# A new order of the pieces on each engine, and of their PSUM banks, in a four-layer transformer kernel

**Trace summary.** The page is one execution under the profiler, slowest core; times in us unless marked ns, Lnnn a source line. Parts: engine busy times, 40 slices in busy tenths (PEclk is TensorE's granted clock), DMA queues, the critical chain, the costliest instruction groups (busy, mean ns, idle before and its releaser), DMA issues.

```text
span 353.9 us, 10632 instructions; the slowest of 8 cores (349.5 to 353.9 us)
## 1 busy us (share of the span) xinstructions
PE 309.8 (88%) x4352; PEld 236.5 (67%) x4352; DVE 259.1 (73%) x606; ACT 219.1 (62%) x516; POOL 92.2 (26%) x116
## 2 busy tenths in 40 slices
PE   2599999998989998978999999898898777877995
PEld 1388889787756785766866776676675545655784
DVE  2023376878789898995778985869999999998511
ACT  2524464556755658669895666875986354832891
POOL 4721000220463028002356116103204442320110
PEclk9999999999999999999999999999999899998999
DMA  6840250144003000000200000000000000000001
GB/s 138 249 155 0 20 141 0 53 85 141 10 22 110 9 3 3 2 3 9 77 9 18 4 17 2 3 2 9 9 2 10 18 6 13 2 9 2 4 15 45
DMA packets 9823, 12.63 MB, mean 36 GB/s; under 512 B 1688, under 2 KB 7856, under 8 KB 9776
## 3 DMA queue, kind: packets, MB, share of 16 engines
q1 hardware_dynamic: 9776, 11.96, 12.3%
HBM read 9.84 MB, written 0.54 MB: 29 GB/s over the span
## 4 chain that ended last, share of the span: by engine, by line
PE 53%; DVE 26%; ACT 11%; issue 3%; DMA 2%; POOL 2%; SPq 2%; DVEq 0%; POOLq 0%
PE pair L707 10%; PE pair L730 9%; PE pair L773 6%; DVE mx L980 6%; DVE wide L982 6%; PE pair L758 5%; PE pair L787 3%; PE pair L792 3%; ACT wide L908 3%; DMA w0h<-in_hidden_dram 2%; DVE stats L829 2%; PE pair L803 2%; PE pair L807 2%; DVE x L1012 2%; PE pair L868 2%
## 5 line engine op out<-in xcount | busy, mean ns | idle before, releaser
L954 POOL TENSOR_SCALAR km<-kT,konst 128x256 f32<-128x256 f32 x48 | 44.0, 928 | 138.4 <-ACT kT L817 55.2
L908 ACT ACTIVATE wide<-pair 128x1024 f32<-128x1024 f32 x48 | 48.6, 1023 | 30.0 <-PE pair L773 29.7
L773 PE MATMUL pair<-konst,wide 128*128 128x128 f32 x384 | 51.4, 280 | 4.4 <-DVE wide L982 4.1
L773 PEld LDWEIGHTS pair<-konst,wide 128*128 128x128 f32 x384 | 43.4, 143 | 15.4 <-DVE wide L982 7.8
L980 DVE TENSOR_REDUCE mx<-pair 128x16 f32<-128x1024 f32 x40 | 48.6, 1216 | 4.7 <-PE pair L758 4.4
L982 DVE TENSOR_TENSOR wide<-pair,mx 128x1024 f32<-128x1024 f32 x40 | 49.0, 1225 | 1.4
L858 POOL TENSOR_SCALAR wide<-x,mv,rstd 128x128 f32<-128x128 f32 x32 | 25.7, 810 | 73.5 <-ACT rstd L841 73.4
L878 ACT ACTIVATE xn<-pair,table 128x64 f32<-128x64 f32 x112 | 35.8, 406 | 10.5 <-PE pair L868 10.4
L758 PE MATMUL pair<-km,qT 32*64 32x256 f32 x768 | 31.2, 400 | 3.5 <-ACT wide L1364 0.8
L1012 DVE TENSOR_TENSOR x<-pair,x 128x256 f32<-128x256 f32 x40 | 16.8, 420 | 23.5 <-PE pair L803 10.3
L787 PE MATMUL pair<-wide,vb 128*32 128x64 f32 x1536 | 26.4, 220 | 3.4 <-ACT wide L908 2.3
(11 more groups left out here) (145 smaller groups left out, 574.5 us busy)
## 6 DMA issues: line engine op xcount, KB each, us to landing
layer<-in_layer_dram SPq DMA_DIRECT2D x3, 896.0 KB, 7.1
layer<-in_layer_dram SPq DMA_DIRECT2D x3, 512.0 KB, 4.9
km<-kT SPq DMA_DIRECT2D x48, 32.0 KB, 1.8
w0h<-in_hidden_dram SPq DMA_DIRECT2D x3, 450.0 KB, 8.8
wide<-probs_by_expert SPq DMA_DIRECT2D x4, 256.0 KB, 4.1
x<-in_x_dram SPq DMA_DIRECT2D x4, 128.0 KB, 5.1
ctx<-in_ctx_dram SPq DMA_DIRECT2D x4, 128.0 KB, 7.3
wide<-probs_by_expert SPq DMA_DIRECT2D x4, 128.0 KB, 4.1
```

The source lines that it names most:

```text
L773: ins = pe.transpose(b[:, t:t + 128], G.ss[:, 2 * c + rr, a:a + 128], ident)
L908: act.activation(G.pT[:, :, 4 * c:4 * c + 4, :].rearrange("k p h q -> k p (h q)"), two_banks(name)[:].rearrange("k (p n) -> k p n", p=2), ...
L954: pool.tensor_scalar(G.km[:, j, :], G.kT[:], konst[:, K_OWN + j:K_OWN + j + 1], None, ALU.mult)\
```

**Old kernel.**

- time, median of 3 runs: 356.45 us (354.12 to 356.48)
- profiled execution, span of its slowest core: 353.9 us (cores 349.5 to 353.9)
- TensorE matmul busy: 309.8 us, 88%
- VectorE busy: 259.1 us, 73%
- ScalarE busy: 219.1 us, 62%
- GpSimd busy: 92.2 us, 26%
- chain that ended last: TensorE 53%, VectorE 26%, ScalarE 11%, issue 3%
- mean granted TensorE clock: 0.990 to 0.998 of full speed

**Computes.**

```python
# layer 0
q, k, v = nx @ Wq, context @ Wk, context @ Wv
weights = softmax(einsum('bth,bph->btp', q, k) * H ** -0.5)
combined = concatenate([nx, einsum('btp,bph->bth', weights, v), cond])
probs = softmax(combined @ router_W + router_b)
h = silu(einsum('btc,ecr->bter', combined, e_w1) + e_b1)
routed = sum((einsum('bter,erh->bteh', h, e_w2) + e_b2) * probs[..., None], axis=-2)
g = sigmoid(silu(combined @ gate_w1 + gate_b1) @ gate_w2 + gate_b2)
x = x + g * (routed @ out_w + out_b)
# layer 1 (2 and 3 alike; layer 3 turns q and k by rotary angles)
xm1 = _ln(x) * (1 + scale_sa) + shift_sa
q, k, v = split(xm1 @ qkv_w + qkv_b)
x = x + gate_sa * (attention(q, k, v) @ sa_proj_w + sa_proj_b)
qc, kc, vc = _ln(x) @ q_w + q_b, *split(context @ kv_w + kv_b)
x = x + attention(qc, kc, vc, mask) @ ca_proj_w + ca_proj_b
xm3 = _ln(x) * (1 + scale_ff) + shift_ff
x = x + gate_ff * (gelu(xm3 @ fc1_w + fc1_b) @ fc2_w + fc2_b)
```

**Modification.** The instructions of the pieces stay. Three things change: all numbers in `PLACES`; the cost constants and the hops between engines with which `Timetable` keeps its clock, taken from a trace; and a new term in that clock, which adds 0.095 us where TensorE goes from one layout of its array to another. The diff, cut to its core (of `PLACES` some kinds are shown):

```diff
-PE_MM, PE_TURN, PE_SCORES, PE_MIX = 0.45, 0.12, 1.07, 1.915
-ACT_256, ACT_BIAS, ACT_SBUF, ACT_1024, ACT_VALUES, ACT_MODULATE, ACT_TABLE = 0.275, 0.365, 0.46, 0.915, 0.75, 1.17, 1.3
-POOL_ADD = 0.75
-DVE_256, DVE_PTR, DVE_1024, DVE_SMALL, DVE_STATS, DVE_APPLY, DVE_ROTARY = 0.345, 0.4, 1.2, 0.16, 0.615, 0.515, 1.6
-HOP, TO_PE_HOP, PE_HOP, SAME_HOP = 0.12, 0.16, 0.2, 0.1
+PE_MM, PE_TURN, PE_SCORES, PE_MIX, PE_REGRID = 0.432, 0.1095, 0.96, 1.72, 0.095
+ACT_256, ACT_BIAS, ACT_1024, ACT_VALUES, ACT_MODULATE, ACT_TABLE = 0.27, 0.36, 0.91, 0.785, 1.165, 1.28
+POOL_ADD, POOL_APPLY, POOL_KEY, POOL_ZERO = 0.7, 1.55, 0.91, 2.4
+DVE_256, DVE_PTR, DVE_1024, DVE_SMALL, DVE_STATS, DVE_APPLY, DVE_ROTARY, DVE_MASKED = 0.336, 0.393, 1.2, 0.16, 0.62, 0.517, 1.755, 3.72
+LATER = {"pe": {"pe": 0.0, "act": 0.2, "dve": 0.205, "pool": 0.25, "sp": 0.2},
...
-    "k0": "24 20 58 64",
-    "s0": "52 35 78 75",
-    "route p": "28",
-    "rexp0": "96 84 198 162",
-    "silu0": "120 132 204 215",
-    "silu1": "113 123 219 201",
-    "silu3": "118 148 250 203",
-    "h01m": "454 471 553 530",
-    "h11m": "466 469 556 532",
-    "h12m": "740 755 840 825",
-    "h02m": "742 757 847 823",
-    "x3": "1072 1052 1066 1062",
+    "k0": "14 24 72 69",
+    "s0": "35 36 104 101",
+    "route p": "52",
+    "rexp0": "106 94 172 176",
+    "silu0": "98 96 190 199",
+    "silu1": "100 142 205 189",
+    "silu3": "149 154 242 221",
+    "h11m": "432 497 595 509",
+    "h01m": "433 500 601 505",
+    "h02m": "714 775 861 818",
+    "h12m": "715 780 855 822",
+    "x3": "1054 1063 1072 1069",
...
             for a in p.after:
-                start = max(start, ends[a][1] + self.hop(ends[a][0], p.engine))
+                start = max(start, ends[a][1] + LATER[ends[a][0]][p.engine])
...
             for b in banks:
-                start = max(start, bank_free[b] + (TO_PE_HOP if holder[b] else 0.0))
+                start = max(start, bank_free[b] + (BANK_HOP if holder[b] else 0.0))
             if p.table is not None and p.table != table:
                 start += ACT_TABLE
                 table = p.table
+            if p.engine == "pe" and p.grid != grid:
+                start += PE_REGRID
+                grid = p.grid
...
-                put(G, "ap" + tag, "pool", 2 * 0.45, lambda pool: pool_apply(pool, G, tag), "rstd" + tag)
+                put(G, "ap" + tag, "pool", POOL_APPLY, lambda pool: pool_apply(pool, G, tag), "rstd" + tag)
...
-            put(G, "kp" + tag, "pool", 2 * 0.7, lambda pool: pool_keys(pool, G, tag), "kT" + tag, *last[-1:])
+            put(G, "kp" + tag, "pool", 2 * POOL_KEY, lambda pool: pool_keys(pool, G, tag), "kT" + tag, *last[-1:])
```

More of the change, by code:

```diff
@@ L35 @@
     "load cols": "3",
-    "zero": "49 8 141 4",
+    "st0": "4 20 44 71",
     "load cond": "5",
[L38 to L49, removed]
-    "k0": "24 20 58 64",
[L51 to L54, removed]
@@ L111 @@
[L111 to L127, removed]
@@ L338 @@
-    "f03m": "1044 1040 1057 1041",
-    "h03m": "1070 1049 1064 1059",
-    "h13m": "1069 1050 1063 1058",
-    "y3m": "1071 1051 1065 1060",
-    "x3": "1072 1052 1066 1062",
-    "store": "1073 1053 1067 1068",
+    "rstd0": "6 21 55 76",
+    "zero": "7 31 9 77",
+    "load cT0": "8",
+    "fold k p": "10",
+    "load x1": "11",
+    "fold k": "12",
+    "ap0": "13 22 63 79",
+    "k0": "14 24 72 69",
+    "load cT1": "15",
+    "load ctx0": "16",
+    "load fold v": "17",
+    "load h1": "18",
@@ new lines @@
+    "kT0": "19 30 74 83",
+    "nT0": "23 27 86 85",
+    "load x2": "25",
+    "xn0": "26 32 102 97",
+    "load ctx1": "28",
+    "load h2": "29",
+    "pairs": "33",
+    "load h0": "34",
+    "s0": "35 36 104 101",
+    "sub0": "38 37 105 110",
+    "exp0": "42 39 107 114",
+    "load g2": "40",
+    "probs0": "45 41 112 117",
+    "silu cond": "43",
+    "half": "46",
+    "fold v p1": "47",
+    "fold v p0": "48",
+    "turn0": "49 50 123 126",
+    "fold v": "51",
+    "route p": "52",
+    "pd0": "59 53 124 143",
@@ new lines @@
+    "load wo": "54",
+    "evid0": "61 56 134 145",
+    "load fold e": "57",
+    "load cT23": "58",
+    "tab0 p": "60",
+    "ev0": "62 65 138 158",
+    "fold e p1": "64",
+    "load x3": "66",
+    "fold e p0": "67",
+    "lg0": "89 68 144 163",
+    "route": "70",
+    "rsub0": "99 73 162 175",
+    "h1": "75 108 182 167",
+    "load ctx2": "78",
+    "h0": "80 84 164 171",
+    "load ctx3": "81",
+    "tab0": "82",
+    "pre0": "88 87 181 184",
+    "h2": "90 115 224 186",
+    "load L1a": "91",
@@ new lines @@
+    "fold e": "92",
+    "pre1": "93 125 200 180",
+    "rexp0": "106 94 172 176",
+    "tab1 p": "95",
+    "silu0": "98 96 190 199",
+    "silu1": "100 142 205 189",
+    "load mask": "103",
+    "pre2": "109 119 231 209",
+    "route0": "111 120 196 183",
+    "g0": "128 113 218 215",
+    "pen": "132 116 118 185",
+    "tab1": "121",
+    "tr0": "122 141 204 192",
+    "h3": "130 127 223 193",
+    "silu2": "129 148 237 222",
+    "pr0": "131 150 216 195",
+    "tanh0": "135 133 236 235",
+    "load L1b": "136",
@@ new lines @@
+    "e0": "137 146 241 228",
+    "gate0": "139 156 251 240",
+    "e1": "140 161 248 226",
+    "pre3": "147 151 232 213",
+    "silu3": "149 154 242 221",
+    "e2": "152 170 260 239",
+    "spread0": "153 160 249 208",
+    "r0": "155 169 250 233",
+    "r1": "157 179 262 234",
+    "r2": "159 187 269 243",
+    "gt0": "165 198 271 247",
+    "bk0": "166 201 276 252",
+    "x0": "168 214 282 255",
+    "st1a": "173 219 293 256",
+    "rstd1a": "174 227 309 264",
+    "ap1a": "177 229 317 268",
@@ new lines @@
+    "nT1a": "178 230 325 270",
+    "xn1a": "188 238 331 274",
+    "k1s": "191 244 340 280",
+    "kT1s": "194 245 345 289",
+    "q1s": "197 253 339 277",
+    "load L2a": "202",
+    "km1s": "203 259 350 290",
+    "v1s": "206 263 398 320",
+    "qT1s": "207 261 348 278",
+    "kp1s": "210 258 351 294",
+    "sa1s": "211 265 354 300",
+    "s1s": "212 266 355 306",
+    "vb1s": "217 272 399 323",
+    "sub11s": "220 281 374 307",
+    "sub01s": "225 286 365 324",
+    "turn01s": "246 296 392 332",
@@ new lines @@
+    "exp01s": "254 301 396 333",
+    "turn11s": "257 287 403 334",
+    "exp11s": "267 297 406 335",
+    "mix1s": "273 308 415 353",
+    "rec1s": "275 312 420 358",
+    "passed p": "279",
+    "k1x": "283 295 380 360",
+    "oT1s": "284 319 423 359",
+    "p1s": "285 327 429 367",
+    "passed": "288",
+    "kT1x": "291 298 385 368",
+    "gt1s": "292 330 438 371",
+    "bk1s": "299 344 444 375",
+    "x1s": "302 352 449 384",
+    "st1b": "303 361 453 386",
+    "km1x": "304 337 431 407",
@@ new lines @@
+    "rstd1b": "305 366 458 393",
+    "rows0 p": "310",
+    "rows2 p": "311",
+    "ap1b": "313 369 460 395",
+    "nT1b": "314 376 462 402",
+    "rows0": "315",
+    "kp1x": "316 342 413 370",
+    "rows2": "318",
+    "xn1b": "321 379 471 404",
+    "q1x": "322 382 474 408",
+    "qT1x": "326 387 478 412",
+    "sa1x": "328 388 485 417",
+    "s1x": "329 391 487 419",
+    "v1x": "336 405 448 357",
+    "vb1x": "338 411 454 394",
+    "sub01x": "341 397 499 430",
+    "b1x": "343 381 506 445",
@@ new lines @@
+    "turn01x": "346 414 502 440",
+    "exp01x": "347 416 511 443",
+    "sub11x": "349 410 501 426",
+    "turn11x": "356 421 518 434",
+    "exp11x": "362 424 523 435",
+    "load L2b": "363",
+    "rows1 p": "364",
+    "mix1x": "372 428 524 451",
+    "rows1": "373",
+    "rec1x": "377 439 530 461",
+    "oT1x": "378 442 537 466",
+    "p1x": "383 450 541 472",
+    "x1x": "389 463 547 476",
+    "st1m": "390 464 548 479",
+    "load L3a": "400",
+    "rstd1m": "401 468 549 480",
+    "ap1m": "409 469 559 484",
@@ new lines @@
+    "nT1m": "418 475 563 488",
+    "xn1m": "422 486 567 490",
+    "f11m": "425 491 585 503",
+    "f01m": "427 494 592 496",
+    "h11m": "432 497 595 509",
+    "h01m": "433 500 601 505",
+    "y1m": "436 512 603 519",
+    "gt1m": "437 514 608 533",
+    "st2c": "441 483 598 507",
+    "bk1": "446 520 615 538",
+    "rstd2c": "447 516 617 517",
+    "x1": "452 527 616 554",
+    "tab2 p": "455",
+    "st2a": "456 531 620 558",
+    "load L3b": "457",
+    "rstd2a": "459 532 622 560",
+    "ap2a": "465 539 623 564",
@@ new lines @@
+    "tab2": "467",
+    "nT2a": "470 542 631 569",
+    "xn2a": "473 546 634 571",
+    "ap2c": "477 525 618 535",
+    "k2s": "481 551 635 577",
+    "kT2s": "482 553 640 583",
+    "v2s": "489 579 659 619",
+    "nT2c": "492 540 647 545",
+    "vb2s": "493 593 670 628",
+    "xn2c": "495 578 654 555",
+    "q2s": "498 552 637 584",
+    "km2s": "504 562 650 591",
+    "qT2s": "508 565 644 587",
+    "kp2s": "510 566 649 589",
+    "sa2s": "513 574 656 596",
+    "s2s": "515 576 657 597",
+    "sub12s": "521 580 665 599",
@@ new lines @@
+    "turn12s": "522 602 683 609",
+    "sub02s": "526 590 664 613",
+    "turn02s": "528 610 672 625",
+    "exp12s": "529 606 689 612",
+    "k2x": "534 662 688 604",
+    "exp02s": "536 614 678 630",
```

(167 more changed lines are left out.)

272 lines of the change are left out of this document (9 added, 263 removed).

**Effect.** The edit saved 4.5% of the run time.

The changed kernel takes 339.81 us (338.50 to 340.68, 4 runs); the kernel before took 355.87 us beside it (354.12 to 356.48, 4 runs). The ratio is 0.955, with a 95% interval of 0.951 to 0.960: 16 us, or 4.5%, faster.

The account below looks back on a forecast made before the run. TensorE, busy 309.8 of 353.9 us, was taken to bound the kernel. From 356.45 us, 5.5 (middle idle time) and 1.5 (start) came off and 1 (table loads) was added: 350.5 us, between 343 and 357.5 us.

Parts of the forecast that it names:

- What bounds the kernel: Whole kernel: TensorE, busy 309.8 of 353.9 us, keeps its 4352 matmuls; only its 44.1 us of idle time can shrink.
- How much of the idle time comes back: TensorE from 60 to 330 us: about a fifth of its 27.9 us idle time is recovered, 5.5 us.
- Which costs misled the order before: GpSimd's normalization apply: planned at 0.9 us, takes 1.6; TensorE waits 6.2 us in five waits for its tile.
- The start: First 20 us: scores of groups 0 and 1 ahead of the routing products fill 1.5 of 10.9 us idle.
- ScalarE's tables: ScalarE: table changes go from 18 to about 26, 1.28 us each, 10 us more; 1 us reaches TensorE.
- The other side: Whole kernel: small plan errors and two added table loads win nothing and add 2.5 us: 359 us; slower by over 1%, 0.13.

**Why the prediction was wrong.**

The forecast was 350.5 us, between 343 and 357.5 us; 339.8 us was measured. The direction was right, the size was not.

**What bounds the kernel.** It was said that TensorE's work stays and that only its idle time, 44.1 of 353.9 us, can shrink. That held in the main: idle time fell to 31.4 us, 12.7 of the 15.0 us between the two profiled spans (the other 2.3 us are less busy time), and over seven orders of the same pieces TensorE's busy time stayed between 305.3 and 309.8 us while its idle time went from 47.8 down to 29.2 us and the time from 358.5 down to 337.0 us.

**How much of the idle time comes back: the step that failed.** One fifth of the 27.9 us in which TensorE stood still between 60 and 330 us was to be recovered, 5.5 us, and nothing of the 5 us that came after. That share was a guess with no row behind it. Between 60 and 330 us 8.1 us came back (27.92 to 19.86), 6.3 of them before 260 us, and 1.7 us after 330 us. So 9.8 us stand against 5.5. The forecast took the waits singly, each as a slip of one piece that a better place mends. But the order moves all groups against each other: VectorE worked 179.2 us instead of 164.9 us between 60 and 260 us, which left less of its work for the end, and the chain that ended last ran through VectorE for 15% of the span instead of 26%. How much of the idle time this shift alone gives back wasn't measured by itself.

**Which costs misled the order before.** The forecast named GpSimd's normalization, planned with 0.9 us and measured with 1.6. The waits for it did fall from 6.2 to 0.5 us. But it is a small part of the gain. A local search, which moved pieces in the order and asked the kernel's own clock for the planned span, gave an order for only GpSimd's costs corrected that took 348.1 us, hardly less than one with none corrected (348.8 us); with all of them corrected the same search gave 337.0 us. Which of the others weighs most was not tried on the chip. The kernel plans its banks with a clock of its own; by that clock with the corrected costs, setting one group of costs back to its old value and keeping order and banks changes the planned span as follows (us; the third column is the order searched with the old costs down to the changed kernel's planned span). This is planned, not measured:

```
costs set back                      before  the change  searched, old costs
TensorE, preparation of weights      -3.1      -3.3        -7.0
TensorE, change of array layout      -3.6      -1.2        -2.6
VectorE                              -2.1      -1.5        -2.1
GpSimd                               -1.0       0.0        -2.2
TensorE, products of the layers      +6.4      +9.6        +6.9
```

By this plan GpSimd is one part among several, about 1 us in the order before and nothing in the change's. The 7.0 us in the third column hang on the banks: with those that the corrected costs choose for the same order they are 3.0 us, much as in the other two. So the plan doesn't say which cost misled the search.

**The start.** 1.5 us was to come from the first 20 us, as the scores of groups 0 and 1 move ahead of the routing products, which had waited for their load; 2.9 us came. In the changed kernel these scores run at 11.1 us and the routing products, without a wait, at 16.4 us; before, the routing products waited for 1.7 us, and the first scores ran at 19.5 us. The same mechanism, and about twice as large.

**ScalarE's tables.** About 26 loads of a function table were foreseen; it is 27 instead of 18, 1283 ns each, 11.5 us more. The forecast charged 1 us of it to TensorE. No loss shows, though no run isolates it: summed over the list of waits, TensorE waited 7.3 us for ScalarE, where it was 8.9 us before. One load of the changed kernel, between its neighbours:

```profile
68.19 1.15 ACT L1189 ACTIVATE wide<-wide 128x512 f32<-128x512 f32 x2
69.36 1.28 ACT L816 ACT_TABLE_LOAD   x1
70.65 0.30 ACT L843 ACTIVATE rstd<-mv,konst 128x2 f32<-128x2 f32 x1
```

The Trainium skill, "ScalarE: Activation LUTs", section "What ACT_TABLE_LOAD costs", gives about 1283 ns for the load itself, and this trace agrees. The section adds a drain of about 1380 ns; here the load starts 0.02 us after the instruction before it has ended, and the next one 0.01 us after the load, so this switch cost 1.3 us and not 2.7.

**The other side** was that a new order is only a plan, and its gain might not arrive. That danger is real, only not in this change: an order for which the old costs planned 8.9 us less than before took 358.5 us, 3.6 us more than the kernel before beside it (354.9 us).

**The main cause** is the order of the pieces on the engines. With it alone, all costs left as they were, the kernel took 341.7 us against 354.9 us for the kernel before, and TensorE was idle for 31.8 instead of 44.1 us. Durations near the chip's help to find such an order: searched with the old costs down to the changed kernel's planned span, an order gave 348.8 us, and searched much further 343.6 us; searched with the new costs down to the changed kernel's planned span, 337.0 us. That is one order for each search, and one more with the old costs missed its forecast from the new ones by 5 us, so the difference between two single orders is no sharper than a few us. What the banks add beyond the order, 1.9 us by the medians, is not settled.

**What to carry to other kernels.**

Where one engine is near its limit and the rest is waiting, reordering can be worth several per cent, and the yardstick is the total idle time of that engine, not the one wait on top of the list: with GpSimd's durations alone corrected, the waits for its tile fell to 0.9 us, and the kernel still took 348.1 us. Before trusting a planned order, plan the present kernel with corrected durations too; of a gain that the wrong costs promise, some two thirds can be missing (17.6 us planned, 5 to 6 measured), or it can turn into a loss. Differences of a few us between two plans still have to be timed.

**What the runs showed of the hardware.**

The durations of the preparation depend on when it runs. The same 16 routing products of four columns, from the order of time of the kernel before, and then of the changed kernel:

```profile
15.99 3.55 PE L1458 MATMUL pair<-w0h,cond_of_pairs 128*128 128x4 f32 x16 [1.68 <-DMA w0h<-in_hidden_dram]
```

```profile
16.38 1.85 PE L1462 MATMUL pair<-w0h,cond_of_pairs 128*128 128x4 f32 x16
```

They start within 0.4 us of each other in the two kernels, and take 3.55 and 1.85 us. Ahead of them TensorE had been idle for 1.68 us in the first and had been busy for most of 12.6 to 16.4 us in the second. The change's new cost for this piece is 3.48 us, near the first, so the corrected table is wrong again here: by its own reordering the kernel made it stale.

The slow rate isn't confined to these products. In the kernel before, two like pairs of products of 256 columns:

```profile
28.45 1.06 PE L707 MATMUL pair<-cT_all,w0k 128*128 128x256 f32 x2
...
33.95 0.60 PE L730 MATMUL pair<-xn,w0h 128*128 128x256 f32 x2
```

On its slowest core, the products take the longer durations from the start to about 29.7 us. The changed kernel begins slow too, is fast at 16.4 us, and then slow once more. In five-microsecond stretches of its core 0:

```profile
20.00:25.00 5.00, 5.00 (x25) 5.00 (x25) 0.70 (x4) 0.66 (x2) 2.54 (x4) 0.50 0.45 166
25.00:30.00 5.00, 5.00 (x21) 4.64 (x21) 0.68 (x4) 0.00 (x0) 0.00 (x0) 0.50 0.01 4
30.00:35.00 5.00, 5.00 (x23) 4.22 (x21) 0.24 (x1) 3.34 (x9) 1.57 (x2) 0.79 0.01 3
35.00:40.00 5.00, 5.00 (x47) 4.66 (x46) 1.89 (x8) 3.64 (x7) 0.00 (x0) 1.00 0.00 0
```

The granted clock, the third number from the end, is 0.50 (1.2 of 2.4 GHz) until some time after 30 us, while TensorE is busy throughout. In the kernel before, the same column reads 1.00 in all of these stretches, as in the first of them, on its core 0:

```profile
20.00:25.00 5.00, 5.00 (x21) 4.21 (x20) 1.45 (x8) 2.13 (x6) 1.36 (x2) 1.00 0.32 121
```

Yet its routing products at 15.99 us took twice what they take in the changed kernel, and its other products were slow until 29.7 us. So in this case the granted clock of the first 30 us isn't a full account, and durations of like instructions have to be held beside it. The Trainium skill, "TensorE: Matmul & The Clock Gate", section "What's actually happening", has the throttled state as the default that activity releases. The slow products at the start of both kernels agree with that; the drop before 20 us in the changed kernel, with TensorE busy for 12 of the first 20 us and idle for no more than 0.6 us at a time after 11.2 us, isn't explained by the runs.

The low stretch lasts differently long on the cores of one execution. In the changed kernel the three cores with a mean granted clock of 0.87 to 0.91 from 20 to 60 us took 331.7 to 334.9 us; the five with 0.83 to 0.85 took 335.3 to 338.9 us. The metric takes the slowest core, so the length of this stretch may be worth some us in it. It isn't a loss against the kernel before, whose products were slow until 29.7 us as well.
